# Latent attention: where the next head's value weights are split within the third step

### What is the reference?

```python
q = (rmsnorm(h @ Wq_a, q_norm_w) @ Wq_b).reshape(B, T, 16, 192)
kv = (rmsnorm(h @ Wkv_a, kv_norm_w) @ Wkv_b).reshape(B, T, 16, 128 + 128)
q_pass, q_rot = q[..., :128], rope(q[..., 128:])
k_pass, v = kv[..., :128], kv[..., 128:]
k_rot = broadcast(rope(h @ Wk_rope))
scores = einsum('bqhd,bkhd->bhqk', [q_pass, q_rot], [k_pass, k_rot]) / sqrt(192)
p = softmax(causal(scores))
out = einsum('bhqk,bkhd->bqhd', p, v).reshape(B, T, 16 * 128) @ Wo
```

### What was edited?

The splitting of the next head's value weights moves within the third step. On ScalarE the copy goes from the end of the step to the place right behind the copy of the key product. On VectorE the subtraction goes from the end of the step to the place behind the step's four masked score reductions. TensorE's program is the same.

```diff
 # ScalarE
                 if prepares(s, 2):
                     keep_wp(nxt, slot)
+                    split_values(nxt)
                 if prepares(s, 3):
                     keep_wvo(nxt, slot)
...
                 if prepares(s, 0):
                     split_keys(nxt, slot)
-                if prepares(s, 2):
-                    split_values(nxt)
 # VectorE
                                                  ALU.add, ALU.min, low[:, n.off % 2, i:i + 1])\
                            .then_inc(masked_ready, 1)
+                if prepares(s, 2):
+                    split_values(nxt)
                 if for_pair(s):
...
                 if prepares(s, 0):
                     split_keys(nxt, slot)
-                if prepares(s, 2):
-                    split_values(nxt)
```

### What did one profiled run look like?

The page is one execution under the profiler, slowest core; times in us unless marked ns, Lnnn a source line. Parts: engine busy times, 40 slices in busy tenths (PEclk is TensorE's granted clock), DMA queues, the critical chain, the costliest instruction groups (busy, mean ns, idle before and its releaser), DMA issues. The chain is left out here.

```text
span 2608.7 us, 40258 instructions
## 1 busy us (share of the span) xinstructions
PE 2242.7 (86%) x12222; PEld 1859.3 (71%) x12223; DVE 1461.7 (56%) x3143; ACT 1047.3 (40%) x2344; POOL 340.8 (13%) x462
## 2 busy tenths in 40 slices
PE   5788787499996769999999999998596999999995
PEld 4566565377775758888888888887375887887884
DVE  3645645767764647777777677776633224223345
ACT  3754736144443534444444444443422223233321
POOL 0100100433431300000000000000471000000024
PEclk8889898699998979999999999999697999999998
DMA  5332422300001010100001000000565214124136
GB/s 171 91 87 71 133 65 89 129 1 0 0 1 39 0 37 29 29 18 23 25 28 29 17 24 25 28 17 1 189 245 173 76 56 145 56 67 139 56 113 201
DMA packets 75031, 177.55 MB, mean 68 GB/s; under 512 B 9520, under 2 KB 25904, under 8 KB 71344
## 3 DMA queue, kind: packets, MB, share of 16 engines
q1 hardware_dynamic: 58816, 118.74, 15.0%
q0 software_dynamic: 16112, 57.68, 6.7%
HBM read 102.98 MB, written 49.28 MB: 58 GB/s over the span
## 5 line engine op out<-in xcount | busy, mean ns | idle before, releaser
L2351 PE MATMUL e_psum<-e_w_hi,e_xt_hi 128*128 (+1 forms) x560 | 228.0, 407 | 22.3 <-DVE e_xt_lo L2299 9.5
L2351 PE MATMUL e_psum<-e_w_hi,e_xt_lo 128*128 (+1 forms) x560 | 221.3, 395 | 0.0
L2351 PE MATMUL e_psum<-e_w_lo,e_xt_hi 128*128 (+1 forms) x560 | 221.1, 395 | 0.0
L1510 ACT ACTIVATE d_probs<-d_probs,d_low 128x128 f32<-128x128 f32 (+3 forms) x256 | 142.4, 557 | 95.1 <-DVE d_low L1600 95.0
L1627 DVE SCALAR_TENSOR_TENSOR x_res<-d_psum,d_rinv,x_res 128x512 f32<-128x512 f32 x256 | 173.2, 738 | 2.4 <-PE d_psum L1647 2.4
L366 DVE CUSTOM_DVE_ANT_0 a_masked<-a_psum,a_mask 128x256 f32<-128x256 f32 (+3 forms) x256 | 114.8, 487 | 105.8 <-PE a_psum L478 97.1
L2327 DVE TENSOR_TENSOR e_product<-e_gated,e_psum 128x512 f32<-128x512 f32 x70 | 48.1, 687 | 222.6 <-PE e_psum L2351 220.1
L490 PE MATMUL a_psum<-ident,a_probs 128*128 128x128 f32 x640 | 97.0, 307 | 65.1 <-DVE a_probs_t L381 38.8
L311 ACT ACTIVATE a_probs<-a_masked,a_low 128x256 f32<-128x256 f32 (+3 forms) x256 | 140.4, 561 | 8.6 <-DVE a_low L366 8.6
L1600 DVE CUSTOM_DVE_ANT_0 d_probs<-d_psum,d_mask 128x128 f32<-128x128 f32 (+3 forms) x256 | 116.6, 489 | 48.3 <-PE d_psum L1684 35.9
L1611 DVE TENSOR_TENSOR d_pt_lo<-d_psum,d_pt_hi 128x512 fp32r<-128x512 f32 (+1 forms) x192 | 103.7, 596 | 68.9 <-ACT d_pt_hi L1515 68.9
(11 more groups left out here) (315 smaller groups left out, 6326.1 us busy)
## 6 DMA issues: line engine op xcount, KB each, us to landing
e_raw<-d_weights_dram POOLq DMA_DIRECT2D x27, 1024.0 KB, 7.3
e_xs<-slot_in SPq DMA_DIRECT2D x70, 256.0 KB, 2.7
slot_out<-e_ys SPq DMA_DIRECT2D x54, 256.0 KB, 2.0
slot_in<-zeros SPq DMA_DIRECT2D x4, 3328.0 KB, 15.8
head_raw<-c_heads_dram SPq DMA_DIRECT2D x16, 768.0 KB, 4.2
a_q_stack<-a_qk_hi SPq DMA_DIRECT2D x32, 256.0 KB, 3.7
a_xn<-b_weights_dram SPq DMA_DIRECT2D x8, 1024.0 KB, 7.6
b_raw<-b_weights_dram SPq DMA_DIRECT2D x8, 1024.0 KB, 4.9
```

The lines of the kernel that those rows point to most:

```text
L1510: act.activation(part, part, ACT.Exp, bias=low[:, n.off % 2, i:i + 1], scale=-1.0, accum_out=rowsum[:, n.off % 2, i:i + 1]).then_inc(exp_r ...
L2351: ins = pe.matmul(out, a, c, start=first and i == 0, stop=last and i == 2)
```

### How fast was the old version?

| what | value |
|---|---|
| time, median of 3 runs | 2606.59 us (2601.9 to 2607.28) |
| profiled execution | 2611.12 us, span 2608.7 us |
| TensorE matmul busy, whole span | 2242.7 us (86%) |
| VectorE busy, whole span | 1461.7 us (56%) |
| ScalarE busy, whole span | 1047.3 us (40%) |
| latent attention, 940 to 1790 us: TensorE / VectorE / ScalarE busy | 807.43 / 607.77 / 368.04 us of 850 |
| granted TensorE clock in that stretch | 0.96 of full speed |

### What was predicted before the run?

TensorE was taken to bound the latent attention. Waits and low clock removed save 29.6 us, added waits cost 3 us, net about 27 us: 2606.6 - 27 = 2580 us, 8 times in 10 between 2572 and 2592 us.

### What happened to the run time?

New time over old: 0.9889, so faster.

The changed kernel takes 2575.61 us (median of 4 runs, 2566.62 to 2578.08) against 2604.24 us before (4 runs): ratio 0.9889, 95% interval 0.9872 to 0.9906, or 24 to 33 us less. Measured once more on another occasion the ratio was 0.9884 (0.9863 to 0.9904). The profiled execution took 2566.62 us, with a span of 2564.6 us. It was the fastest of its four, and the profiled execution of the kernel before, at 2611.12 us, was slower than all of its four timed runs, so the two spans are 44 us apart. The latent attention, from the last statistics ahead of it to the first behind it, is 35.5 us shorter; the other 8.6 us lie in stages that the change does not touch.

A forecast was written before the change was run, and what follows sets the result against it.

The forecast's parts named there:

- The price of the waits: TensorE's waits for VectorE's split at the third step's value-weight product would go, saving 8 x 1.92 + 7 x 0.32 us.
- The price of the low clock: Granted clock of 0.62 for 4 us behind each long wait would return to 1.00, saving 1.5 us in 8 heads.
- The added waits: Third-step masks slip 0.1 to 0.2 us, fourth-step VectorE idle time mostly goes: 0.2 us in 15 heads, 3 us lost.
- The strongest way to the other side: Later masks hold TensorE's third-step output product, clock falls there: 31.5 us lost against 29.6 won, 2608.5 us; no chance given.

### Why the time fell by 29 us

The main cause: TensorE, which is busy for 807 of 850 us in this stage, waited for VectorE's subtraction that splits the next head's value weights, and no longer does. The wait was 17.5 us in 15 heads before and is nil after, and the latent attention is 35.5 us shorter by the two traces. With ScalarE's copy alone moved the kernel took 2602.9 us, ratio 0.9999, with 17.3 us of waits; with only VectorE's subtraction moved ahead of the turning of the rotary queries, it took 2582.36 us, ratio 0.9918, and the eight long waits were gone. So the gain is in the subtraction's place in VectorE's order. In the full change ScalarE's copy has to move with it, since the program has VectorE stop at the subtraction until the copy is there; no run moved the subtraction so far ahead alone.

Point by point:

- **The price of the waits** (predicted 8 x 1.92 + 7 x 0.32 us) was a little too low. Between heads of equal clock, the step with the long wait is 2.12 us longer (16.10 against 13.98 us), and that with the short wait 0.56 us (12.33 against 11.77 us, means over the heads): 0.2 us more than the idle time in the row. That row counts from the end of the matmul before it, while without a wait the product starts 0.11 us behind that matmul's start, well before its 0.27 us are over.
- **The price of the low clock** (predicted 1.5 us in each of the 8 heads) had the right size and was counted too often. A step with the low clock took 17.66 us, one with the same 1.92 us wait and the clock up 16.10 us: 1.56 us. With eight matmuls put into the wait, all eight steps took about 16.1 us and the kernel 2591.76 us, ratio 0.9966, so the low clock is a cost by itself. But it came behind seven of eight waits in the trace of the kernel before, and behind five of eight with ScalarE's copy alone moved. So the gain hangs on how often it comes: with seven falls the traces of the kernels before and after give 31.8 us in these steps, with five it would be 28.7 us by the same prices, an estimate; the medians differ by 29 us. That the number of falls makes the runs of one kernel differ is likely but not shown. Behind one such wait the granted clock was 0.62 over 4 us and 0.90 over the next 2 us, so by an estimate from these two TensorE was at 1.2 GHz for 3.4 us and at 2.4 GHz for the rest; the prediction took the first 4 us alone. The Trainium skill ("TensorE: Matmul & The Clock Gate", section "Terms") puts the penalty at the throttled time times the share of the clock that is taken. By that rule the estimate is 1.7 us, and the trace's 1.56 us agrees within 0.2 us.
- **The added waits** are the step that failed. The prediction had ScalarE's later output copy delay VectorE's masked score reductions, and TensorE wait for them, 0.2 us in each of 15 heads, 3 us; they measured nothing. The copy did take VectorE's idle time ahead of the masks, but the first mask slipped by only some 0.05 us, not 0.1 to 0.2 us. The last of the four, which TensorE's output product needs, did not slip at all: it waits for TensorE's own last scores, and starts 0.54 us behind the start of that matmul before and after. The step with the slipped mask is 14.28 us long before and 14.27 us after, as a mean over seven heads. In the fourth step most of VectorE's 1.78 us of idle time went, as predicted, and 0.21 us were left.
- **The strongest way to the other side** (the masks hold the output product, and the clock falls there) was absent. With the subtraction moved ahead of the masks, the last mask starts 0.72 us behind TensorE's last score matmul, and TensorE does wait, 0.16 us a head, 2.4 us over 14 heads, at full clock.

The misses go different ways: the waits are worth 3.3 us more than predicted, the added waits 3 us less, and the falls of the clock 1 to 4 us less, by how often they came. So the 2580 us predicted lie 4 us from the 2575.61 us measured, and part of that closeness is luck. What stays open: with the subtraction ahead of the masks the kernel was 9.6 us slower than the changed one, side by side; the traces place 3.1 us of that in the steps with the later masks and most of the rest in a stage that neither touches.

### What carries over to other kernels?

Where the bounding engine waits for an engine that is itself half idle, look at what stands ahead of the awaited instruction in that engine's program order: an operation whose inputs have been ready for long can be moved to a place where its engine would wait anyway. Find that place in the rows: here VectorE was idle for 0.76 us behind the masks, room for the 0.82 us subtraction, and for only 0.48 us ahead of them, which the moved copy used up. Ask of a helper's delay which of its instructions the bounding engine needs: a slip of the first mask had gone by the last. Count a wait of TensorE at more than its idle time: here 0.2 us, and behind most of the long waits the low clock, came on top.

### What was not expected of the hardware?

The same wait of 1.92 us, in the same place of the loop body, was followed by the low clock in one head and not in the next: granted 0.57 to 0.62 over some 4 us, or 1.00 throughout, and the step 17.66 or 16.10 us. A wait of 0.32 us was never followed by it. Steps with the same order of work can therefore differ by 1.6 us, and one trace doesn't show how often.
